# Two adaptive-layernorm transformer layers on one core: GpSimd's weight splits, filler products and the modulation products are moved around the stage passages

## The chip, the cores and the metric

The kernel runs on one core of a Trainium2 chip. The metric is the device time of one execution in microseconds (us), as the median of several runs. TensorE is called PE here, VectorE DVE, ScalarE ACT, GpSimd POOL and SyncE SP, as in the profile.

## What is computed

x is 1024 tokens of 256 channels in float32. Two layers follow each other, and each does this, with its own weights:

```python
mod = (silu(c) @ wmod).reshape(1, 6, 1, -1)          # sa, ca, ga, sb, cb, gb
ga, gb = ((2 * (g >= 0) - 1) * maximum(abs(g), 0.25) for g in (ga, gb))
h = layernorm(x) * (1 + ca) + sa
x = x + ga * attention(h)
h = layernorm(x) * (1 + cb) + sb
x = x + gb * mixture_of_experts(h)
```

Layer 0 has an attention of 32 heads of 8 channels (8 key and value heads) and 16 gated experts plus a shared one; layer 1 has four single-head attentions in a row and 64 squared-relu experts plus shared ones. A router scores the experts for each token (sigmoid of logits, a choice of groups, then of experts) and gives their weights.

## The kernel before

The activations live transposed in SBUF: `xT`, and the normed input of a stage as a sum of two parts, `h_hi` (rounded to the matmul's type) and `h_lo` (the rest). Weights are split in the same way, and a product is made of three matmuls (`three_parts`, L400). The splits of weights are POOL's work: a copy gives the high part, a subtraction the low one.

The program is a row of blocks, and all engines meet between two blocks. In order: `first_load`, `first_norm` (L359), `attention0_heads` (L495), `attention0_output` (L1024), `experts` for layer 0 (L1343), `attention1` (L1848) with a loop over four layers, `experts` for layer 1. Within a block each engine has its own instruction list, written out by hand; it works it off in order and waits on semaphores. So what is queued behind a waiting instruction waits too.

A norm is a `NormPart` (L227), for one half of the tokens (512). PE turns `xT` to tokens (`turn_in`), DVE takes the statistics (`stats`), DVE computes the reciprocal root by three Newton steps in twelve small linked instructions (`invert`, L289 to L303, here called the root chain; its last instruction raises `rstd_ready`), ACT and DVE scale the tokens (`scale_act`, `scale_dve`, `scale_rest`), PE turns them back (`turn_back`), ACT and DVE apply the modulation and make `h_hi` and `h_lo` (`finish_act`, `finish_scale`, `finish_low`).

`first_norm` runs both halves. POOL meanwhile splits the attention weights (`Attention0Weights.split`, L437) and those of the output projection (`Attention0Output.split`, L974). PE makes the modulation products (`Modulation.products`, L125: 24 matmuls with one column each, which show as 48 in the trace), DVE makes six columns of factors from them (`columns`, L138) and raises `mod.ready`; only then does PE turn back. At its end PE runs three filler products (`keep_busy`, L80) whose result nobody reads.

`attention0_output` is the passage from attention to the experts. DVE takes the root chain of half 0 and then the residual (`ao.residual`), ACT scales, PE makes the output products of half 1, turns half 0 back and half 1 in. POOL splits the first two expert units and the router's weights (`exp.split`, `router.split`), which it begins as soon as they have landed.

`experts` for layer 0 opens with the up products of unit 0 (half 0), `begun.turn_back`, the router's logits of both halves, `down(0, 0)`, `turn_scores`, `up(0, 1)`, the modulation products of layer 1, `down(0, 1)`, and `router.turn`, which waits for DVE's choice of experts (`Router.choose`, L1157; its end is `cw_ready`). In the middle of the choice DVE does `times_up(0, 1)`, which needs the result of `up(0, 1)`. PE then goes through the experts. `experts` for layer 1 opens in the same way, without modulation products.

Of the kernel before, what the change touches and what calls it, by code (L numbers as in the profile page):

```python
# [16 lines left out]
D = 256  # L17
# [40 lines left out]
class Chip:  # L58
# [20 lines left out]

    def keep_busy(self, bank, n):  # L80


        for _ in range(n):
            self.nc.tensor.matmul(self.ps[:, bank, :], self.ident[:], self.xT[:, 0, 0:HALF], start=True, stop=True)

# [11 lines left out]
class Modulation:  # L97
# [26 lines left out]

    def products(self, pe, bank):  # L125
        pe.wait_ge(self.act_done, 1)
        pe.wait_ge(self.w_in, 16)
        for m in range(6 * NC):
            for k in range(NC):
                last = self.nc.tensor.matmul(self.chip.ps[:, bank, m:m + 1], self.w[:, k, m * P:(m + 1) * P],  # L130
                                             self.c_act[:, k:k + 1], start=(k == 0), stop=(k == NC - 1))
        last.then_inc(self.mm_done, 1)

# [225 lines left out]
def first_norm(nc, chip, parts, beside, mod):  # L359

    block_of = nc.Block()
    with block_of as block:
        @block.gpsimd
        def _(pool):
            beside.split(pool)

# [44 lines left out]
class Attention0Weights:  # L411
# [24 lines left out]

    def split(self, pool, repq_r, id_r, ident):  # L437
        nc, order = self.nc, Order(pool, self.order_sem)
# [4 lines left out]
        for k in range(NC):  # L443
            order.mark(nc.gpsimd.tensor_copy(self.wd[0][:, k], wide[k]))
        order.link(nc.gpsimd.tensor_copy(self.wv[0][:], v))
        for k in range(NC):
            order.mark(nc.gpsimd.tensor_tensor(self.wd[1][:, k], wide[k], self.wd[0][:, k].bitcast(F32),
                                               ALU.subtract))
# [11 lines left out]
class Attention0:  # L460
# [28 lines left out]

    def split(self, pool):  # L490
        self.weights.split(pool, self.repq_r, self.id_r, self.chip.ident)
        self.output.split(pool, self.nc.gpsimd)


def attention0_heads(nc, chip, att, norm, T_BANKS, M_BANKS):  # L495
# [15 lines left out]
    with ExitStack() as ctx:  # L511
# [433 lines left out]
        def _(pool):  # L945
            pool.wait_ge(att.zeroed, 3)
            for g in range(KV_HEADS):
                pool.wait_ge(score_free, s_place["rep", g][0] + 1)
                if g >= 2:
                    pool.wait_ge(max_free, maxima_of((g - 1) * NH - 1))  # L950
                    pool.wait_ge(score_free, exps_done((g - 1) * NH - 1, STEPS - 1))
                for h in (0, 2, 1, 3):
                    rows = slice(h * QUAD, (h + 1) * QUAD)
                    nc.gpsimd.tensor_copy(kk[g % 2][rows, h, :], krep[rows, g % KREPS, :]).then_inc(att.kk_done, 1)  # L954


# [67 lines left out]
def attention0_output(nc, chip, ao, parts, beside, exp, T_BANKS, M_BANKS):  # L1024
# [4 lines left out]
    with nc.Block() as block:  # L1029
# [7 lines left out]
        @block.gpsimd  # L1037
        def _(pool):
            exp.split(pool)
            for weights in beside:  # L1040
                weights.split(pool)

        @block.tensor
        def _(pe):
            ao.turn(pe, 1, T_BANKS)
            for c in range(NC):
                ao.product(pe, 1, c, M_BANKS)
            parts[0].turn_back(pe)
            ao.done(pe, 1)
            parts[1].turn_in(pe)  # L1050

        @block.vector
# [290 lines left out]
def experts(nc, chip, tag, exp, layer, router, begun, next_parts, beside=(), mod=None, out=None, a=None):  # L1343
# [13 lines left out]
    w_hi, w_lo, w_split, down_mm, E = exp.w_hi, exp.w_lo, exp.w_split, exp.down_mm, exp.n_experts  # L1357
    RINGS = 4
    n = f"e{tag}_"
    with ExitStack() as ctx:  # L1360
# [110 lines left out]
        def _(pe):  # L1471
# [47 lines left out]
            if gated:  # L1519
                begun.turn_back(pe)  # L1520
                router.logits(pe, 0)
                begun.done(pe)
                router.logits(pe, 1)
                down(0, 0)
                router.turn_scores(pe)
                up(0, 1)
                mod.products(pe, router.BANK + 1)
                down(0, 1)
                pe.wait_ge(mod.kept, 1)
                router.turn(pe)  # L1530
            else:
                router.logits(pe, 0)
                begun.turn_back(pe)
                begun.done(pe)
                router.logits(pe, 1)
# [47 lines left out]
        def _(act):  # L1583
# [38 lines left out]
            if gated:  # L1622
# [12 lines left out]
                act_hh(0, 1)  # L1635
                mod.keep(act, router.BANK + 1)
            else:
# [766 lines left out]
```

## Time and profile before

| what | us |
|---|---|
| median of 3 runs | 1146.64 (1145.26 to 1148.6) |
| the profiled execution, its own time | 1144.94 |
| its span, first to last instruction | 1143.1 |
| PE busy | 1054.2 (92%) |
| DVE busy | 805.8 (70%) |
| ACT busy | 603.0 (53%) |
| POOL busy | 213.6 (19%) |

The span's times are us from its first instruction. TensorE has two clock levels here, 2.4 and 1.2 GHz; the profile gives the granted clock of a stretch as a share, 1.00 being 2.4 GHz and 0.50 being 1.2 GHz. The mean over the span is 0.969.

### The profile page before, as it was taken

The numbers are of one execution on the slowest core, as the hardware profiler recorded it, in microseconds if no ns is written. First come the engines' busy times: TensorE is split into PE (matmuls) and PEld (weight loads), VectorE is DVE, ScalarE is ACT, GpSimd is POOL, SyncE is SP. The second block draws the span as 40 slices with busy tenths as digits, with TensorE's granted clock in tenths as the row PEclk, the third lists the DMA queues.
The fourth block names the chain that finished last, engine by engine and source line by source line (L and its number), as shares of the span: only waits on it lengthen the run. The fifth ranks groups of instructions, "written<-read, shape, count | busy, mean of one in ns | idle before, by whom it ended". The sixth has DMA issues, their size and how long they took to land. (4 is left out here: it accounts for less than half of the span.)

```text
span 1143.1 us, 15368 instructions
## 1 busy us (share of the span) xinstructions
PE 1054.2 (92%) x5466; PEld 704.3 (62%) x5466; DVE 805.8 (70%) x1230; ACT 603.0 (53%) x831; POOL 213.6 (19%) x166
## 2 busy tenths in 40 slices
PE   6889899989999998699999899999999979999997
PEld 5443333333333333477888678888888857888886
DVE  7588888888888883655666776483755856777766
ACT  1327767777677678232222255353544336666664
POOL 4200101011010100233545100000000512544430
PEclk7888999999999999779999999999999999999999
DMA  4000000000000000304233010000000103654542
GB/s 140 1 1 1 1 1 1 1 1 1 1 1 1 1 1 1 111 2 167 97 127 103 3 39 20 0 18 0 0 0 1 47 28 83 164 141 138 141 121 68
DMA packets 27656, 50.73 MB, mean 44 GB/s; under 512 B 7216, under 2 KB 14128, under 8 KB 27600
## 3 DMA queue, kind: packets, MB, share of 16 engines
q1 hardware_dynamic: 27600, 49.99, 14.9%
q8 instruction: 34, 0.56, 0.2%
q14 instruction: 22, 0.18, 0.1%
HBM read 48.61 MB, written 1.38 MB: 44 GB/s over the span
## 5 line engine op out<-in xcount | busy, mean ns | idle before, releaser
L893 DVE TENSOR_REDUCE ac_mxp<-ps 128x2 f32<-128x1024 f32 (+1 forms) x337 | 310.9, 962 | 55.9 <-PE ps L702 55.8
L868 ACT ACTIVATE ac_p<-ps 128x1024 f32<-128x1024 f32 x256 | 248.2, 1024 | 72.1 <-PE ps L713 68.7
L702 PE MATMUL ps<-a_kk,ac_qa 64*128 64x512 f32 x512 | 162.9, 474 | 36.4 <-DVE ac_mxp L893 31.5
L702 PEld LDWEIGHTS ps<-a_kk,ac_qa 64*128 64x128 f32 x512 | 68.1, 186 | 150.8 <-DVE ac_mxp L893 120.8
L713 PE MATMUL ps<-ac_qb,a_kk 64*128 64x512 f32 x512 | 136.0, 435 | 3.1 <-ACT ac_p L868 1.4
L727 PE MATMUL ps<-ac_p,a_vall 128*32 128x512 f32 x1024 | 137.0, 608 | 0.1
L1450 DVE TENSOR_TENSOR e_hl<-e_hf,e_hh 128x512 fp32r<-128x512 f32 x96 | 103.1, 1111 | 43.2 <-ACT e_hh L1605 42.5
L954 POOL CAST a_kk<-a_krep 32x1024 fp32r<-32x1024 f32 x32 | 33.2, 1037 | 321.3 <-ACT ac_p L868 292.5
L1707 DVE TENSOR_TENSOR e_hf<-e_t,e_cwb 128x512 f32<-128x512 f32 x96 | 86.3, 925 | 9.3 <-POOL e_hl L1450 8.9
L713 PEld LDWEIGHTS ps<-ac_qb,a_kk 64*128 64x128 f32 x512 | 62.5, 187 | 25.1 <-ACT ac_p L868 11.0
L1589 ACT ACTIVATE a_out<-ps 128x512 f32<-128x512 f32 x68 | 40.7, 599 | 61.2 <-PE ps L406 60.0
L1589 ACT ACTIVATE e_a<-ps 128x512 f32<-128x512 f32 x34 | 20.3, 597 | 92.8 <-PE ps L406 92.8
L1605 ACT ACTIVATE e_hh<-e_hf 128x512 fp32r<-128x512 f32 x96 | 55.6, 621 | 23.6 <-DVE e_hf L1707 23.0
L1338 POOL MEMSET e_zero<- 128x1 f32 x2 | 0.2, 98 | 330.1 <-PE ps L406 239.4
L2092 ACT ACTIVATE b_pth<-ps 128x1024 fp32r<-128x1024 f32 x32 | 32.9, 1028 | 50.0 <-PE ps L1984 50.0
L406 PE MATMUL ps<-h_hi,e_wh 128*128 128x512 f32 x136 | 55.1, 405 | 3.2 <-PEq L1029 3.1
L1492 PE MATMUL ps<-e_hh,b_qkh 128*128 128x512 f32 x136 | 54.7, 402 | 2.7 <-ACT e_hh L1605 2.7
L1694 DVE TENSOR_TENSOR e_t<-e_a,ps 128x512 f32<-128x512 f32 x34 | 23.4, 688 | 46.7 <-PE ps L406 32.6
L1492 PE MATMUL ps<-e_hh,b_qkl 128*128 128x512 f32 x136 | 54.7, 402 | 0.0
L406 PE MATMUL ps<-h_hi,b_qkh 128*128 128x512 f32 x136 | 54.2, 398 | 0.3 <-PEq L1865 0.3
L406 PE MATMUL ps<-h_lo,e_wh 128*128 128x512 f32 x136 | 54.4, 400 | 0.0
L406 PE MATMUL ps<-h_hi,e_wl 128*128 128x512 f32 x136 | 54.4, 400 | 0.0
(259 smaller groups left out, 2149.1 us busy)
## 6 DMA issues: line engine op xcount, KB each, us to landing
e_cwb<-e_cwd SPq DMA_DIRECT2D x64, 256.0 KB, 3.9
e_raw<-in_experts SPq DMA_DIRECT2D x34, 256.0 KB, 2.6
e_cwb<-e_cwd SPq DMA_DIRECT2D x16, 512.0 KB
e_raw<-in_experts SPq DMA_DIRECT2D x17, 384.0 KB, 3.2
mo_w<-in_wmod SPq DMA_DIRECT2D x2, 1536.0 KB, 7.8
x_tok<-in_x SPq DMA_DIRECT2D x2, 512.0 KB, 4.6
out_x<-a_out SPq DMA_DIRECT2D x4, 256.0 KB, 2.3
a_out<-in_rep_k SPq DMA_DIRECT2D x1, 512.0 KB, 8.6
```

What stands on the lines that cost most here:

```text
L406: last = nc.tensor.matmul(pe_out, w(k), m(k), start=(opens and i == 0), stop=(closes and i == n - 1))
L702: last = nc.tensor.matmul(ps[:, bank + i, :], qa[rows, u % 2, j * P:(j + 1) * P], kk[g % 2][rows, h, half * HALF:(half + 1) * HALF], start ...
L713: last = nc.tensor.matmul(ps[:, bank + tile, :], kk[group_of(u)[0] % 2][rows, head_of(pair, tile), kt * P:(kt + 1) * P], qb[rows, u % 2, : ...
L727: last = nc.tensor.matmul(ps[h * QUAD:(h + 1) * QUAD, PVB, :], vall[:, group_of(u)[0], kt, :], probs[:, step % SLOTS, h, :], start=(kt == ...
L868: nc.scalar.activation(probs[:, step % SLOTS, pair::2, :], ps[:, bank:bank + 2, :], ACT.Exp, scale=SCALE).then_inc(score_free, 1)
L893: nc.vector.tensor_reduce(flat[:, p:p + size], ps[:, bank:bank + size, :], AX.X, ALU.max)\
L954: nc.gpsimd.tensor_copy(kk[g % 2][rows, h, :], krep[rows, g % KREPS, :]).then_inc(att.kk_done, 1)
L1450: op(hl[:, ring, :], source, hh[:, ring, :].bitcast(F32), ALU.subtract).then_inc(hl_done, 1)
L1492: return nc.tensor.matmul(chip.ps[:, c * NH + half, :], w[slot][:, WUP + c * P:WUP + (c + 1) * P], h[:, ring, :], start=opens, stop=closes ...
L1589: nc.scalar.activation(a[:, parity, :], chip.ps[:, bank, :], ACT.Silu if gated else ACT.Relu)\
L1605: nc.scalar.activation(hh[:, ring, :], source, ACT.Copy).then_inc(hh_done, 1)
L1707: nc.vector.tensor_tensor(hf[:, ring, :], t[:, t_slot, half, :], cwb[:, cw_slot, half, :], ALU.mult)\
```

## The change

Five things are changed.

1. In `first_norm` POOL makes the high parts of the attention weights as before, then waits for `mod.ready` before the low parts and the three constant copies.
2. `Attention0Output.split` goes from there into the heads block: POOL does it behind the `a_kk` copies of group 1.
3. In `attention0_output` POOL waits for `rstd_ready` of half 0 before any of its splits.
4. Filler products of 256 columns are added: 3 before and 7 behind the turns in `attention0_output`, 5 behind `turn_back` in the layer-1 experts. `keep_busy` gets a width.
5. The modulation products of layer 1 are made in two parts of 12 matmuls: the first right behind the router's logits, ahead of `turn_scores` and `down(0, 0)`, the second behind `up(0, 1)`. They go to bank 1 instead of bank 7, so PE now waits for their copy (`mod.kept`) before `down(0, 1)`, which writes that bank, and no longer behind it.

```diff
-    def keep_busy(self, bank, n):
+    def keep_busy(self, bank, n, width=HALF):
         for _ in range(n):
-            self.nc.tensor.matmul(self.ps[:, bank, :], self.ident[:], self.xT[:, 0, 0:HALF], start=True, stop=True)
+            self.nc.tensor.matmul(self.ps[:, bank, 0:width], self.ident[:], self.xT[:, 0, 0:width], start=True, stop=True)
...
-    def products(self, pe, bank):
+    def products(self, pe, bank, kinds=range(6)):
...
-        for m in range(6 * NC):
+        for m in range(kinds.start * NC, kinds.stop * NC):
...
-        last.then_inc(self.mm_done, 1)
+        if kinds.stop == 6:
+            last.then_inc(self.mm_done, 1)
...
-    def split(self, pool, repq_r, id_r, ident):
+    def split(self, pool, repq_r, id_r, ident, columns_ready):
...
         order.link(nc.gpsimd.tensor_copy(self.wv[0][:], v))
+        pool.wait_ge(columns_ready, 1)
         for k in range(NC):
             order.mark(nc.gpsimd.tensor_tensor(self.wd[1][:, k], wide[k], self.wd[0][:, k].bitcast(F32),
...
-        self.output.split(pool, self.nc.gpsimd)
...
                     nc.gpsimd.tensor_copy(kk[g % 2][rows, h, :], krep[rows, g % KREPS, :]).then_inc(att.kk_done, 1)
+                if g == 1:
+                    pool.wait_ge(att.kk_done, 2 * GQ)
+                    ao.split(pool, nc.gpsimd)
+                    pool.wait_ge(ao.w_split, 1)
...
         def _(pool):
+            pool.wait_ge(parts[0].rstd_ready, parts[0].k + 1)
             exp.split(pool)
...
                 ao.product(pe, 1, c, M_BANKS)
+            chip.keep_busy(T_BANKS[0], 3, D)
             parts[0].turn_back(pe)
             ao.done(pe, 1)
             parts[1].turn_in(pe)
+            chip.keep_busy(T_BANKS[0], 7, D)
...
                 router.logits(pe, 1)
+                mod.products(pe, MOD_BANK, range(0, 3))
+                router.turn_scores(pe)
                 down(0, 0)
-                router.turn_scores(pe)
                 up(0, 1)
-                mod.products(pe, router.BANK + 1)
+                mod.products(pe, MOD_BANK, range(3, 6))
+                pe.wait_ge(mod.kept, 1)
                 down(0, 1)
-                pe.wait_ge(mod.kept, 1)
                 router.turn(pe)
             else:
                 router.logits(pe, 0)
                 begun.turn_back(pe)
+                chip.keep_busy(0, 5, D)
                 begun.done(pe)
...
-                mod.keep(act, router.BANK + 1)
+                mod.keep(act, MOD_BANK)
```

POOL's list from the first norm to the heads block, before (`ap_` are the attention weights, `ao_` those of the output projection):

```order
L445 CAST ap_wv<-ap_w 128x128
L447 ISA
L447 TENSOR_TENSOR ap_wd<-ap_w,ap_wd 128x640 x2
L450 TENSOR_TENSOR ap_wv<-ap_w,ap_wv 128x128
L454 CAST ap_rk_r<-a_out 128x1024
L455 CAST a_id_r<-ident 128x128
L457 CAST a_repq_r<-ap_rq 128x256
L977 CAST ao_wh<-ao_hf 128x512
L978 TENSOR_TENSOR ao_wl<-ao_hf,ao_wh 128x512
L362 UNCONDITIONAL_BRANCH
L944 UNCONDITIONAL_BRANCH
L954 COPY a_kk<-a_krep 32x1024 x32
```

And of the change:

```order
L452 TENSOR_TENSOR ap_wv<-ap_w,ap_wv 128x128
L456 CAST ap_rk_r<-a_out 128x1024
L457 CAST a_id_r<-ident 128x128
L459 CAST a_repq_r<-ap_rq 128x256
L363 UNCONDITIONAL_BRANCH
L945 UNCONDITIONAL_BRANCH
L955 COPY a_kk<-a_krep 32x1024 x8
L982 CAST ao_wh<-ao_hf 128x512
L983 TENSOR_TENSOR ao_wl<-ao_hf,ao_wh 128x512
L955 COPY a_kk<-a_krep 32x1024 x24
```

Two instructions have gone behind eight copies of the next block; the others keep their order, and the new wait stands ahead of the first TENSOR_TENSOR.

PE's list from the last logits of the layer-0 router to the first product of unit 1, before (`r_` is the router, `mo_` the modulation, `e_` an expert unit; L406 on `e_` is an up product, L1492 a down product):

```order
L406 MATMUL ps<-h_hi,r_wl 16x512
L1492 MATMUL ps<-e_hh,e_wh 128x512
L1492 MATMUL ps<-e_hh,e_wl 128x512
L1492 MATMUL ps<-e_hh,e_wh 128x512
L1492 MATMUL ps<-e_hh,e_wl 128x512
L1492 MATMUL ps<-e_hl,e_wh 128x512 x2
L1132 MATMUL ps<-ident,r_sT 128x16 x8
L406 MATMUL ps<-h_hi,e_wh 128x512
```

And of the change:

```order
L407 MATMUL ps<-h_hi,r_wl 16x512
L130 MATMUL ps<-mo_ca,mo_w 128x1 x12
L1140 MATMUL ps<-ident,r_sT 128x16 x8
L1500 MATMUL ps<-e_hh,e_wh 128x512
L1500 MATMUL ps<-e_hh,e_wl 128x512
L1500 MATMUL ps<-e_hh,e_wh 128x512
L1500 MATMUL ps<-e_hh,e_wl 128x512
L1500 MATMUL ps<-e_hl,e_wh 128x512 x2
L407 MATMUL ps<-h_hi,e_wh 128x512
```

The turn of the scores, which DVE's choice waits for, has passed the six down products and stands behind 12 of the modulation's 24 matmuls.

PE's list at the end of `attention0_output`, of the change (L274 turns back, L263 turns in, L84 are fillers):

```order
L407 MATMUL ps<-h_hi,ao_wl 128x512
L84 MATMUL ps<-xT,ident 128x256 x3
L274 MATMUL ps<-ident,a_out 128x128 x8
L263 MATMUL ps<-ident,xT 128x128 x8
L84 MATMUL ps<-xT,ident 128x256 x7
```

Before, the same stretch has the two turns alone.

## Rows read from the trace of the kernel before

**Rows 1.** Windows: us, then busy us (instructions) per engine, PEclk, DMA share, GB/s.

```profile
36.00:92.00 56.00, 46.77 (x158) 24.00 (x158) 39.46 (x49) 19.09 (x24) 8.29 (x8) 0.82 0.00 1
...
513.00:610.00 97.00, 96.46 (x414) 77.28 (x413) 61.37 (x79) 25.88 (x46) 42.05 (x22) 1.00 0.37 126
```

**Rows 2.** Timeline of the first norm: start, duration, engine line op, idle before.

```profile
13.53 7.14 PE L130 MATMUL ps<-mo_ca,mo_w 128*128 128x1 f32 x48
...
14.89 3.03 POOL L447 TENSOR_TENSOR ap_wd<-ap_w,ap_wd 128x640 fp32r<-128x640 f32 x2
...
16.48 1.46 DVE L295 TENSOR_SCALAR lnp_r<-lnp_var 128x8 int32<-128x8 int32 x1
...
22.39 0.17 DVE L302 SCALAR_TENSOR_TENSOR lnp_nm<-lnp_mv,lnp_rs 128x8 f32<-128x8 f32 x1
...
25.29 0.16 DVE L152 TENSOR_TENSOR mod<-mo_t 128x4 f32<-128x4 f32 x1
```

**Rows 3.** Timeline, end of the first norm and start of the heads block.

```profile
28.98 3.65 PE L84 MATMUL ps<-xT,ident 128*128 128x512 f32 x6
...
29.95 2.49 DVE L350 TENSOR_TENSOR h_lo<-ln_hf,h_hi 128x512 fp32r<-128x512 f32 x4
...
32.92 0.47 PE L406 MATMUL ps<-h_hi,ap_wd 128*128 128x512 f32 x1 [0.30 <-PEq L362]
```

**Rows 4.** Timeline of the passage in `attention0_output`.

```profile
470.43 0.16 DVE L295 TENSOR_SCALAR ln_r<-ln_var 128x4 int32<-128x4 int32 x1
...
475.05 0.40 PE L406 MATMUL ps<-h_hi,ao_wl 128*128 128x512 f32 x1
...
477.38 0.25 POOL L1115 TENSOR_TENSOR r_wl<-r_w,r_wh 128x32 fp32r<-128x32 f32 x1
...
478.07 0.16 DVE L302 SCALAR_TENSOR_TENSOR ln_nm<-ln_mv,ln_rs 128x4 f32<-128x4 f32 x1
...
480.35 1.94 PE L273 MATMUL ps<-ident,a_out 128*128 128x128 f32 x8 [4.90 <-ACT a_out L318]
```

**Rows 5.** Timeline, opening of the layer-0 experts up to the second norm half.

```profile
487.06 0.17 DVE L295 TENSOR_SCALAR ln_r<-ln_var 128x4 int32<-128x4 int32 x1 [0.32 <-PEq L1029]
...
489.24 0.16 DVE L302 SCALAR_TENSOR_TENSOR ln_nm<-ln_mv,ln_rs 128x4 f32<-128x4 f32 x1
...
491.98 0.58 ACT L1589 ACTIVATE e_a<-ps 128x512 f32<-128x512 f32 x1
492.63 0.78 ACT L326 ACTIVATE ao_hf<-ps,mod 128x512 f32<-128x512 f32 x1
```

**Rows 6.** Timeline, router and modulation products of the layer-0 experts.

```profile
498.41 0.66 PE L1132 MATMUL ps<-ident,r_sT 16*128 16x16 f32 x8
...
501.91 7.18 PE L130 MATMUL ps<-mo_ca,mo_w 128*128 128x1 f32 x48
...
502.50 0.69 DVE L1694 TENSOR_TENSOR e_t<-e_a,ps 128x512 f32<-128x512 f32 x1
...
507.66 0.29 DVE L1234 TENSOR_TENSOR r_cw<-r_m,r_wi 128x128 f32<-128x128 f32 x1
...
508.95 0.77 PE L1492 MATMUL ps<-e_hh,e_wh 128*128 128x512 f32 x1
...
512.66 0.48 PE L406 MATMUL ps<-h_hi,e_wh 128*128 128x512 f32 x1
```

**Rows 7.** Windows over the modulation products of layer 1.

```profile
501.70:505.00 3.30, 3.30 (x31) 3.26 (x29) 2.98 (x20) 0.63 (x1) 1.08 (x1) 1.00 0.00 0
505.00:508.80 3.80, 3.80 (x21) 3.80 (x21) 2.71 (x20) 0.00 (x0) 0.96 (x2) 0.53 0.00 0
```

**Rows 8.** Timeline of PE, opening of the layer-1 experts.

```profile
934.46 1.09 PE L273 MATMUL ps<-ident,a_out 128*128 128x128 f32 x8 [1.11 <-ACT a_out L313]
938.27 0.44 PE L406 MATMUL ps<-h_hi,r_wh 128*64 128x512 f32 x1 [2.72 <-DVE h_lo L350]
...
942.76 0.71 PE L1132 MATMUL ps<-ident,r_sT 64*128 64x64 f32 x8
```

More of the change, by code:

```diff
@@ L364, in _ @@
         def _(pool):
-            beside.split(pool)
+            beside.split(pool, mod.ready)
         @block.tensor
@@ L488, in load, with split @@
         self.output.load(sp)
-    def split(self, pool):
-        self.weights.split(pool, self.repq_r, self.id_r, self.chip.ident)
-        self.output.split(pool, self.nc.gpsimd)
+    def split(self, pool, columns_ready):
+        self.weights.split(pool, self.repq_r, self.id_r, self.chip.ident, columns_ready)
 def attention0_heads(nc, chip, att, norm, T_BANKS, M_BANKS):
@@ L1357, in experts @@
     w_hi, w_lo, w_split, down_mm, E = exp.w_hi, exp.w_lo, exp.w_split, exp.down_mm, exp.n_experts
-    RINGS = 4
+    RINGS, MOD_BANK = 4, 1
     n = f"e{tag}_"
```

## The prediction

> **What bounds the kernel now.** I read the windows by stage first. Through the layer-0 experts TensorE is busy 96.46 of 97.00 us at a granted clock of 1.00 [rows 1]; what comes earlier or later at the head of such a stage passes to the end one for one. So the passages between the stages are worth a look, and for those I read the timeline.
>
> In the first norm everything hangs on DVE's root chain. Its first instruction, on eight numbers per partition, takes 1.46 us, and it ends at 17.94, where POOL's two subtractions end (14.89 + 3.03 = 17.92) [rows 2]. The chain runs from 16.48 to 22.56. The same twelve instructions with POOL idle run from 487.06 to 489.40, that is 2.34 us [rows 5]. So DVE's small instructions stand behind POOL's large ones. In the passage of attention0_output it is worse: 470.43 to 478.23, 7.80 us, while POOL splits until 477.63 [rows 4]. ACT's scaling waits for that, and PE, whose output products ended at 475.45, sits idle until 480.35 [rows 4].
>
> In the opening of the layer-0 experts the modulation products (501.91 to 508.95) are on PE's path. The clock is 1.00 in their first half and 0.53 in their second [rows 6, 7]: it falls some 3.5 us after they begin, and the down products behind them start at the lower level. In the opening of the layer-1 experts PE idles from 935.55 to 938.27 and then runs twelve products and gets to the turn of the scores 4.49 us later, where twelve at the pace of the layer-0 stage (96.46 / 414 = 0.233 us) are 2.80 [rows 1, 8].
>
> **Part 1, first norm.** POOL's subtractions and copies leave the chain. From 16.48 it then ends at 18.8. From its end to mod.ready (scaling, then the columns) took 25.45 - 22.56 = 2.9 us, which would give 21.7. But the modulation products end at 20.67 [rows 2], and the columns behind them are some 1.2 of those 2.9: 21.9. So mod.ready comes 3.5 us earlier. What follows keeps its length: turn_back, finish, fillers to 32.63, the next block at 32.92 [rows 3]. POOL then does 3.03 us of subtractions and at most 2.3 of the smaller pieces, 21.9 to 27.3; the heads block starts at 29.4, so the weights are ready for it. But the low parts of h (2.49 us in all, 29.95 before, 26.5 now [rows 3]) meet POOL's last pieces. Bounds: nothing, if those are past, to one large piece of 1.46, the longest stall in the rows [rows 2]. I take nothing, since DVE ended before PE's fillers did (32.44 against 32.63) and POOL has 0.8 us of work left by then: **-3.5** (-2.0 to -3.6).
>
> Here the Trainium skill speaks against the change: SBUF — State Buffer, section Who interferes with whom, says that a DVE instruction with two SBUF inputs contends with a GpSimd instruction that reads SBUF, and the subtraction for h_lo has two. By it this term would be up to 1.5 smaller. The rows on the root chain agree that such instructions wait (the first links of it); for this subtraction no row shows it.
>
> **Part 2, the output weights' split** (two instructions, neither longer than the 1.5 of one subtraction in rows 2) goes behind eight copies in the heads block. POOL's next copies wait for the end of unit 1, tens of us later, and its result is wanted only at 456. DVE's work there is maxima read from PSUM. Nothing, at worst 0.5.
>
> **Part 3, passage to the experts.** The root chain ends at 470.43 + 2.34 = 472.8. ACT's four scalings and the step to PE take 480.35 - 478.23 = 2.1, so the tokens could be turned back at 474.9. PE's output products (until 475.3, when the next can issue) and the three fillers are now last. A filler's price: the three of 512 columns took 3.65, at a clock that rose on the way [rows 3], so 0.61 for half the width at most, and by the ratio of turns at the two levels (1.94 for eight at 480.35, 1.09 at 934.46 [rows 4, 8]) 0.34 at least; I take 0.43, three are 1.3 (1.0 to 1.8). Turn_back starts at 476.6 instead of 480.35: 3.75 less. It now runs warm, 1.09 instead of 1.94: 0.85 less. The tail (finish, statistics, low parts on DVE) is unchanged. The seven fillers (3.0) run beside it: turn_back and turn_in end at 478.8, fillers at 481.8, the block at 482.4, so they stay hidden. The residual moves to 473.5 to 476.3 and is off the path. POOL's 7.2 us now run 472.8 to 480.0; their first user is up(0, 0) at 482.4. **-4.6** (-2.8 to -5.2).
>
> The fillers should have PE at 2.4 GHz when the next block opens, where its twelve up products, now at the lower level, would cost 2.8. I put that at nothing: ACT's root-chain wait, scaling and table load come ahead of its first half of the finish, which starts 5.57 after the block's start (492.63 - 487.06 [rows 5]), and none of that is PE's.
>
> **Part 4, modulation products in two parts.** At the upper level 29 weight loads took 3.30 us, so 24 (12 matmuls) take 2.7; at the lower one 21 took 3.80, so 24 take 4.3 [rows 7]. The turn of the scores moves from behind six down products (1.4) to behind the first part (2.7): DVE's choice starts 1.3 later. Times_up(0, 1) in its middle, at 502.50 [rows 6], has to wait for up(0, 1), which now ends at 498.41 - 1.4 + 2.7 + 0.6 + 1.4 + 2.8 = 504.5, so it runs at 504.6, 2.1 later, and cw_ready comes at 507.95 + 2.1 = 510.05. PE: 504.5, second part 2.7, the wait for the copy that bank 1 now forces 0.5, down(0, 1) 1.4: 509.1; it waits for cw_ready until 510.1, turns (0.8) and starts unit 1 at 510.9 instead of 512.66: -1.7. That is with the clock up all through. If it falls once, as now, the run from 508.95 to 512.07 shows the price: 1.6. The first part follows an idle time of 2.6 us and 1.4 us of logits, so I take one fall: **-0.1** (-1.7 to +2.2). POOL's next unit splits start 2 us later, 510 instead of 508, and two of them take 6.7; PE wants the first at 510.9 + 5.6 = 516.5, which covers 3 us more.
>
> **Part 5, layer-1 opening.** Five fillers are 2.15 us (1.7 to 3.05) in a hole of 2.72 [rows 8]. They cost nothing if they fit, 0.3 if not. They replace 4.49 by 2.80 + 0.3 for the gap ahead of the turn: **-1.4** (0 to -1.6). ACT's scores of half 1 are ready by 940.5, before the turn at 941.4.
>
> **Sum.** 3.5 + 0 + 4.6 + 0.1 + 1.4 = 9.6. On the profiled execution, 1144.94: 1135.3. The median of the runs stands 1.7 above that execution, so the forecast is 1137.0. About 0.3% (3.4 us) is what a measurement of this kernel can tell from no change.
>
> **Rivals.**
> - *Clock up throughout.* The halves of the products are too short to bring the clock down. For: the first half of the present ones ran at 1.00 [rows 7]. Part 4 is -1.7: 1135.4. Chance 0.20.
> - *Late choice.* The clock falls in both parts: up(0, 1) and so times_up come 1.6 later, the second part takes 4.3, down and turn run slow, and unit 1 starts at 514.8. Part 4 is +2.2: 1139.3. For: PE idles between the logits; against: busy stretches between the parts are 4.8 us. Chance 0.17.
> - *The residual waits too.* DVE's residual reads PSUM and one SBUF tensor while POOL now splits. If it stands behind POOL as the chain did, its second half ends near 478.3 and turn_in follows late: part 3 loses 2, and with the low parts in part 1 losing 1, 1140.0. The Trainium skill, on the page and section named above, says that an instruction with at most one SBUF input and outside the two-port modes does not contend. By it this rival falls; no row here has a residual beside POOL. Chance 0.06.
> - *The stall is not POOL's.* Then the chain keeps its 6 to 8 us and only parts 4 and 5 are left, less three fillers: about 1145.5. Against: the ends that coincide. Chance 0.03.
> - *Slower: the heads block opens at the lower clock.* Everything behind the first norm shifts by 3.5 us, and from 36 to 92 the clock already falls several times, mean 0.82, so some 20 of 56 us are at 1.2 GHz [rows 1]. If the whole stretch ran there, 36 us more at half speed with PE busy 46.77 / 56 = 0.84 of it cost 36 x 0.5 x 0.84 = 15: 1152. It turns the sign from 23 us more. Against: the work and its waits in that stretch are unchanged. Chance 0.03.
>
> The forecast itself has 0.51.
>
> **Range.** From 1133.0 (clock up, passage at its best, -13.5) to 1141.0 (late choice with parts 1 and 3 at two thirds); beyond it lie the last two rivals and the corners. Faster by over 0.3%: the first four cases, 0.92 after what their corners lose. Within 0.3%: 0.05, most of it the fourth rival. Slower by over 0.3%: 0.03.
>
> **What would show it.** Right: the root chains near 2.4 us in both places; mod.ready near 22; turn_back of the passage near 476.6 less the 3.5, with the fillers directly behind the products; the layer-0 expert block 8.1 us earlier than now; the layer-1 opening 1.4 shorter, no fall of the clock in it. Wrong: root-chain links over 1 us with POOL idle; DVE residuals over 1 us; the heads block longer; the second part of the products ending after cw_ready.

## The result and the profile after

| what | before | after |
|---|---|---|
| median, us (5 runs each on one chip) | 1146.51 (1145.26 to 1148.6) | 1140.71 (1139.75 to 1142.51) |
| the profiled execution's own time, us | 1144.94 | 1139.75 |
| its span, us | 1143.1 | 1138.0 |
| mean granted clock | 0.969 | 0.972 |

The ratio after to before is 0.9956, 95% interval 0.9944 to 0.9968. By the medians the change is faster by 5.8 us, by the ratio by 5.0 (3.7 to 6.4); the forecast was 9.5. Since the stages follow each other, the two traces are compared by their lengths.

| stage, us | before | after | difference |
|---|---|---|---|
| up to the heads block | 32.92 | 28.03 | -4.9 |
| heads, up to the last passage's products | 423.37 | 423.33 | 0 |
| those products to the first product of the experts | 30.77 | 25.80 | -5.0 |
| opening of the layer-0 experts, up to unit 1 | 25.60 | 29.39 | +3.8 |
| unit 1 to the first product of the layer-1 experts | 416.27 | 418.68 | +2.4 |
| from there to the turn of the scores | 13.83 | 12.26 | -1.6 |

Four rows go as forecast or better. The other two, the opening of the layer-0 experts and the stage behind it, give 6.2 us back. From here on part 1 to part 5 are the parts as the prediction numbers them: part 3 is the passage with its ten fillers, part 4 the modulation products in two, part 5 the five fillers in the layer-1 opening. The two pieces of part 4 are called the first and the second part of the products.

**The first norm** after, from the timeline (start, duration, engine, line, operation, idle time before). It answers to [rows 2, 3]:

```profile
11.79 6.86 PE L130 MATMUL ps<-mo_ca,mo_w 128*128 128x1 f32 x48
...
14.83 0.17 DVE L296 TENSOR_SCALAR lnp_r<-lnp_var 128x8 int32<-128x8 int32 x1
...
17.11 0.17 DVE L303 SCALAR_TENSOR_TENSOR lnp_nm<-lnp_mv,lnp_rs 128x8 f32<-128x8 f32 x1
...
20.01 0.16 DVE L153 TENSOR_TENSOR mod<-mo_t 128x4 f32<-128x4 f32 x1
...
20.33 3.04 POOL L449 TENSOR_TENSOR ap_wd<-ap_w,ap_wd 128x640 fp32r<-128x640 f32 x2 [5.84 <-DVE mod L153]
...
24.67 3.04 DVE L351 TENSOR_TENSOR h_lo<-ln_hf,h_hi 128x512 fp32r<-128x512 f32 x4
...
28.03 0.47 PE L407 MATMUL ps<-h_hi,ap_wd 128*128 128x512 f32 x1 [0.58 <-PEq L363]
```

The chain takes 2.45 us instead of 6.08, its first link 0.17 instead of 1.46. POOL's subtractions follow mod.ready directly. It all starts 1.7 us earlier than in the trace of before. Part of that is the clock at the first turns, which was higher in this execution and differs from execution to execution (the products began at 11.79, not 13.53). Another 0.9 us are DVE's two instructions ahead of the chain (`lnp_var`): they took 0.65 and 0.62 us before, with POOL at work, and 0.17 each here. The first of them ran ahead of POOL's copies here, which is the clock's doing again; the second would have stood beside the subtractions, and that is the change's.

That clock decides how much of the gain there is, which the prediction has no term for. With the chain short, mod.ready waits for the modulation products of layer 0. They took 6.86 us here, and 10.24 in the traces of two later versions with the same first norm (products_whole and hidden_no3). Of products_whole:

```profile
13.54 10.24 PE L130 MATMUL ps<-mo_ca,mo_w 128*128 128x1 f32 x48
...
24.83 0.16 DVE L153 TENSOR_TENSOR mod<-mo_t 128x4 f32<-128x4 f32 x1
```

Its chain ends at 18.54, and yet its heads block starts at 32.86, as late as before (32.92). In the other traces with this first norm it starts between 28.00 and 30.15.

**The passage**, to [rows 4]:

```profile
465.66 0.16 DVE L296 TENSOR_SCALAR ln_r<-ln_var 128x4 int32<-128x4 int32 x1
...
467.83 0.16 DVE L303 SCALAR_TENSOR_TENSOR ln_nm<-ln_mv,ln_rs 128x4 f32<-128x4 f32 x1
...
468.23 1.47 POOL L1333 TENSOR_TENSOR e_wh<-e_raw,e_zero 128x768 fp32r<-128x768 f32 x1
...
470.39 1.46 PE L84 MATMUL ps<-xT,ident 128*128 128x256 f32 x6
...
471.55 1.48 POOL L1333 TENSOR_TENSOR e_wh<-e_raw,e_zero 128x768 fp32r<-128x768 f32 x1
...
471.68 1.04 PE L274 MATMUL ps<-ident,a_out 128*128 128x128 f32 x8
...
473.43 3.19 PE L84 MATMUL ps<-xT,ident 128*128 128x256 f32 x14
...
477.16 0.47 PE L407 MATMUL ps<-h_hi,e_wh 128*128 128x512 f32 x1 [0.54 <-PEq L1034]
```

The chain is 2.33 us, the three fillers (six records) take 1.46 and stand directly ahead of the turn, which now takes 1.04 instead of 1.94. The seven run beside DVE and are over 0.5 us before the block's end. The three are on the path: in the trace of the version without them (after_no3, below) the stage in the third row of the table takes 24.66 us instead of 25.80.

**The opening of the layer-0 experts**, to [rows 5, 6]:

```profile
485.60 0.40 PE L407 MATMUL ps<-h_hi,r_wh 128*16 128x512 f32 x1 [2.51 <-DVE h_lo L351]
...
486.54 0.62 PE L407 MATMUL ps<-h_lo,r_wh 128*16 128x512 f32 x1
...
487.38 5.11 PE L130 MATMUL ps<-mo_ca,mo_w 128*128 128x1 f32 x24
492.42 1.03 PE L1140 MATMUL ps<-ident,r_sT 16*128 16x16 f32 x8
...
498.98 0.39 PE L407 MATMUL ps<-h_hi,e_wl 128*128 128x512 f32 x1
...
499.51 0.69 DVE L1704 TENSOR_TENSOR e_t<-e_a,ps 128x512 f32<-128x512 f32 x1 [2.66 <-PE ps L407]
...
504.67 0.29 DVE L1242 TENSOR_TENSOR r_cw<-r_m,r_wi 128x128 f32<-128x128 f32 x1
...
505.02 1.88 PE L1148 MATMUL ps<-ident,r_cw 128*16 128x128 f32 x8 [1.02 <-DVE r_cw L1242]
...
506.55 0.78 PE L407 MATMUL ps<-h_hi,e_wh 128*128 128x512 f32 x1
```

A logit matmul goes from 0.40 to 0.62 us at 486.5, so the clock falls there, before the first part of the products; that part then takes 5.11 us. DVE waits 2.66 us in the middle of its choice for up(0, 1), and PE waits for the choice. The windows of the same stretch (us, busy us and instructions of PE, PEld, DVE, ACT and POOL, granted clock, DMA), to [rows 7]:

```profile
480.00:486.00 6.00, 3.08 (x17) 1.60 (x17) 3.12 (x5) 5.78 (x11) 0.65 (x1) 1.00 0.01 1
486.00:491.00 5.00, 5.00 (x24) 4.27 (x21) 0.00 (x0) 3.33 (x6) 0.70 (x1) 0.55 0.00 0
491.00:497.00 6.00, 6.00 (x24) 5.23 (x25) 2.98 (x14) 0.28 (x1) 0.00 (x0) 0.52 0.00 0
497.00:503.00 6.00, 5.73 (x38) 5.09 (x37) 3.28 (x29) 1.41 (x3) 1.27 (x1) 1.00 0.01 3
503.00:508.00 5.00, 3.98 (x16) 2.53 (x15) 3.08 (x10) 0.00 (x0) 2.88 (x2) 0.56 0.03 7
```

PE is busy without a gap through ten microseconds at 1.2 GHz, and a second fall takes the turn and the start of unit 1. There the first nine matmuls take 3.94 us instead of 2.19, which is 1.8 of the 2.4 us in the fifth row of the table; the rest of that row was not followed.

**The opening of the layer-1 experts**, to [rows 8]: the five fillers end before the idle time does, and no product behind them is slow.

```profile
931.68 2.32 PE L84 MATMUL ps<-xT,ident 128*128 128x256 f32 x10
934.56 0.45 PE L407 MATMUL ps<-h_hi,r_wh 128*64 128x512 f32 x1 [0.56 <-DVE h_lo L351]
...
937.49 0.71 PE L1140 MATMUL ps<-ident,r_sT 64*128 64x64 f32 x8
```

### The profile page after: what moved, and what is told of

The parts are those of the page before. It is cut to its first block and busy times, and to the rows that moved or that the text cites. A ratio compares the mean times of both kernels' runs of the same rounds, so it can differ in the third digit from the quotient of the medians.

```text
span 1138.0 us, 15432 instructions
## 1 busy us (share of the span) xinstructions
PE 1059.7 (93%) x5496; PEld 708.3 (62%) x5496; DVE 797.2 (70%) x1230; ACT 602.9 (53%) x831; POOL 214.4 (19%) x166
## 5 line engine op out<-in xcount | busy, mean ns | idle before, releaser
L1334 POOL TENSOR_TENSOR b_qkl<-e_raw,b_qkh 128x512 fp32r<-128x512 f32 x34 | 53.6, 1576 | 2.7
```

Of the source, the lines that this page charges most:

```text
L1334: nc.gpsimd.tensor_tensor(w_lo[:], raw[:], w_hi[:].bitcast(F32), ALU.subtract).then_inc(self.w_split, 1)
```

## The experiments

Each kernel was timed in five rounds beside the kernel before. The chips differ, so ratios to before are what is compared. The changed kernel itself was timed only in the five runs above; the versions closest to it (turn_first, after_filled, no_second_part) came out near it on other occasions, at 1139.16 to 1140.96. Each version has one trace, of one of its runs. W is the changed kernel with part 4 undone (the first experiment).

### The parts of the change by themselves

**products_whole.** Part 4 undone, all else as changed:

```diff
-                mod.products(pe, MOD_BANK, range(0, 3))
-                router.turn_scores(pe)
                 down(0, 0)
+                router.turn_scores(pe)
                 up(0, 1)
-                mod.products(pe, MOD_BANK, range(3, 6))
-                pe.wait_ge(mod.kept, 1)
+                mod.products(pe, router.BANK + 1)
                 down(0, 1)
+                pe.wait_ge(mod.kept, 1)
                 router.turn(pe)
...
-                mod.keep(act, MOD_BANK)
+                mod.keep(act, router.BANK + 1)
```

> The changed kernel with part 4 alone undone: the modulation products stand whole behind up(0, 1), in bank 7, and turn_scores comes right behind down(0, 0). Theory A, the two parts cost the missing gain: 9 to 10 us under the kernel before (ratio 0.9915 to 0.992), unit 1 of the layer-0 experts starts 25.6 us after the block opens instead of 29.4. Rival B, the loss behind the passage is an accident of the clock and the parts are innocent: 5 to 7 us under the kernel before, as the changed kernel.

Measured: 1136.45 us, ratio 0.9911 (0.9896 to 0.9926). Without part 4 the change gives the forecast's whole gain, 9.5 us, and the opening takes 25.31 us in the trace. So part 4 costs the changed kernel 4.3 us by the medians and 5 by the ratios.

**parts_only.** The kernel before with part 4 alone.

> The kernel before with part 4 alone: products in two parts, bank 1, the wait for the copy ahead of down(0, 1). Theory A: 3.5 to 6 us slower than the kernel before (ratio 1.003 to 1.005), turn_scores 3 us or more later after the logits, unit 1 at 28 to 30 after the block opens. Rival B: within 1.5 us of the kernel before.

Measured: 1147.5 us against 1145.92, ratio 1.0014 (1.0005 to 1.0023). Part 4 loses 1.6 us, between the two forecasts, and less than the 4.3 that it costs in the changed kernel. In the trace the opening is 27.68 us; the first part takes 2.93, and the clock falls behind it, 12.9 us into the block. So part 4 costs more beside the other parts, which had to be explained.

**first_norm_only.** The kernel before with parts 1 and 2 alone.

> The kernel before with parts 1 and 2 alone: POOL's low splits behind mod.ready, the output weights' split in the heads block. Theory A: 3.5 us under the kernel before by the products' end, up to 5 where the clock is up at the first turns. Rival B: 5 us, all of what the changed kernel shows at the head of the heads block. Either: heads block of unchanged length.

Measured: 1142.25 us, ratio 0.9968 (0.9956 to 0.9981), 3.7 us less than before. In its trace the passage (30.80), the opening (25.60) and the layer-1 opening (13.81) are as before, and the heads block starts at 28.41. That execution was the shortest of its seven and had the clock up at the first turns, as the changed kernel's.

**whole_no_fillers.** W without its 15 fillers: the three `keep_busy` lines go.

> products_whole without any of the 15 fillers; both POOL waits stay. Theory A: the passage keeps most of its gain, since three fillers stand on its path (1.3 us back) and the turns may run at the lower clock (0.8 lost); the layer-1 opening loses its 1.5. In all 7.5 to 9 us under the kernel before. Rival: the fillers carry the passage, and without them it gains under 3: 6 us or less under the kernel before.

Measured: 1135.25 us, ratio 0.9912 (0.9891 to 0.9932), the same as W with them and more than either forecast. In the traces the layer-1 opening is 13.71 us without and 12.26 with the five; the passage is 25.28 without the ten, and 24.62 to 25.80 with them. No gain from the ten shows in the passage that they are in.

### What makes the two parts dear

**turn_first.** The changed kernel, `router.turn_scores(pe)` ahead of the first part.

> The changed kernel with the turn of the scores ahead of the first part of the products instead of behind it. Theory A (what makes cw_ready late is that times_up stands in the middle of the choice and waits for up(0, 1), which ends late; the position of the turn is covered): the turn comes 3.5 us earlier, DVE waits longer ahead of times_up, cw_ready and unit 1 stay within 0.7 us, 1140 to 1141.5. Theory B (the late turn of the scores holds the choice up): cw_ready follows the turn and comes 2 to 3.5 us earlier: 1137.2 to 1138.7.

Measured: 1140.96 us (1134.43 to 1143.39), ratio 0.9957 (0.9939 to 0.9974): no different from the change, as theory A has it. The traced execution, though, is one of the short ones (1136.22), with an opening of 26.17 us: in it the first part ran at 2.4 GHz, and the clock fell only behind it. The turn is early, and DVE waits 5.38 us for up(0, 1) instead:

```profile
487.61 0.94 PE L1140 MATMUL ps<-ident,r_sT 16*128 16x16 f32 x8
...
497.31 0.69 DVE L1704 TENSOR_TENSOR e_t<-e_a,ps 128x512 f32<-128x512 f32 x1 [5.38 <-PE ps L407]
...
502.47 0.29 DVE L1242 TENSOR_TENSOR r_cw<-r_m,r_wi 128x128 f32<-128x128 f32 x1
```

```profile
488.48:491.10 2.62, 2.62 (x26) 2.62 (x24) 2.21 (x11) 1.27 (x3) 0.00 (x0) 1.00 0.00 0
```

From the start of times_up to that of r_cw it is 5.16 us here, in the changed kernel (499.51 to 504.67) and in the kernel before [rows 6]. So with the parts the choice ends 5.16 behind times_up, whatever the turn does, and times_up goes with the end of up(0, 1). Everything that PE does between the logits and the end of up(0, 1) is on the path.

**no_first_part** and **no_second_part.** The changed kernel without one `mod.products` line or the other. Each leaves half of the columns of layer 1's modulation uncomputed, so only its time is of use.

> The changed kernel without the first part of layer 1's modulation products: the shift, scale and gate columns of the first norm of layer 1 are not computed. Theory A (all of the first part lies on the path, through up(0, 1), times_up and cw_ready): unit 1 starts earlier by the 2.7 to 5.1 us that the 12 matmuls take, by its clock, 1135.5 to 1138. Theory B (cw_ready has another source, or DVE's choice is the bound as soon as the first part is gone): less than 2 us, 1139 to 1140.7.

> The changed kernel without the second part of layer 1's modulation products: the columns of the second norm of layer 1 are not computed. Theory A (the second part stands beside DVE's choice, which is later): PE idles 2.7 us longer ahead of the turn and unit 1 starts at the same time, 1140 to 1141. Theory B (the second part is on the path, or its one-column matmuls are what brings the clock down for unit 1): 1.5 to 3 us less, 1137.7 to 1139.2.

Measured: 1132.66 us, ratio 0.9881 (0.9859 to 0.9903) without the first part; 1139.68, ratio 0.9932 (0.9913 to 0.9952) without the second. The first is on the path and costs 8 us, more than the 5.1 that it lasts and more than theory A had. In the traces the opening is 4.8 us shorter (24.62); the profiled execution took 1135.87, over the median. The second's interval overlaps the change's: its price is between nothing and some 5 us, and in its trace the opening is no shorter (30.96), with PE idle 2.00 us ahead of the turn. The windows of the kernel without the first part:

```profile
479.16:488.60 9.44, 6.52 (x31) 4.00 (x32) 5.58 (x18) 6.83 (x12) 1.25 (x1) 1.00 0.01 4
488.60:495.50 6.90, 6.76 (x22) 4.84 (x21) 2.97 (x14) 2.90 (x6) 0.10 (x1) 0.51 0.00 0
```

The clock falls 9.5 us into the block with no modulation product in it. So in the changed kernel these products are hit by the fall and don't start it. Whether they lengthen it is open: it lasts 6.8 us here and 10.2 in the changed kernel. In other traces a fall starts 2.4 to 5.5 us after such products begin (3.4 in the kernel before), and no experiment tells whether they have a part in those.

**after_filled.** Nine more fillers where PE idles ahead of the logits of half 1:

```diff
+                chip.keep_busy(0, 9, D)
                 begun.done(pe)
                 router.logits(pe, 1)
                 mod.products(pe, MOD_BANK, range(0, 3))
```

> The changed kernel with nine more fillers of 256 columns in the opening of the layer-0 experts, between the logits of half 0 and those of half 1, where PE idles 2.5 us. Theory A (the idle time ahead of the logits of half 1 starts the fall of the clock, and the first part of the modulation products then runs at 1.2 GHz): the fillers take 9 x 0.25 = 2.2 us and fit, the first part takes 2.7 instead of 5.11 us, up(0, 1) ends some 3.8 us earlier, cw_ready comes near 23.5 us after the block's start instead of 27.5, unit 1 starts 4 to 5.5 us earlier: 1135 to 1137. Theory B (the single-column products bring the clock down by themselves, whatever ran before): the clock falls inside or behind the first part, the opening gets at most 1.5 us shorter: 1139.2 to 1140.7.

Measured: 1139.16 us (1135.39 to 1144.76), ratio 0.9946 (0.9928 to 0.9964). The time is theory B's, but the trace does not decide between the two.

```profile
483.26 4.05 PE L84 MATMUL ps<-xT,ident 128*128 128x256 f32 x18
...
488.52 2.84 PE L130 MATMUL ps<-mo_ca,mo_w 128*128 128x1 f32 x24
491.30 1.03 PE L1140 MATMUL ps<-ident,r_sT 16*128 16x16 f32 x8
...
499.38 0.69 DVE L1705 TENSOR_TENSOR e_t<-e_a,ps 128x512 f32<-128x512 f32 x1 [3.66 <-PE ps L407]
```

```profile
481.00:491.00 10.00, 10.00 (x61) 7.98 (x62) 2.71 (x4) 8.44 (x14) 1.32 (x1) 1.00 0.00 1
491.30:498.00 6.70, 6.70 (x23) 5.47 (x23) 2.97 (x14) 0.49 (x2) 0.00 (x0) 0.51 0.01 2
```

The fillers ran at 1.00. They take 0.45 us each, as the five in the layer-1 opening do (2.32 us for five), and not the 0.25 of the forecast, so the nine last 4.05 us, more than the idle time of 2.51, and put the logits of half 1 back by 1.0. The first part then takes 2.84 us instead of 5.11: with the idle time filled it ran at 2.4 GHz, as theory A has it. But the clock fell right behind it, 13.5 us into the block, and stayed down for 6.8 us, through the turn (1.03, where 0.66 is the duration at 2.4 GHz [rows 6]), the down products and half of up(0, 1), and fell again at 23.7. With that the opening takes 29.28 us, 0.1 less than the change's. PE was busy for 10.00 of 10.00 us ahead of the fall, so idle time is not needed for one.

**after_5_only, after_no7, after_no3.** The changed kernel without the ten fillers in `attention0_output`, without the seven, and without the three:

```diff
                 ao.product(pe, 1, c, M_BANKS)
-            chip.keep_busy(T_BANKS[0], 3, D)
             parts[0].turn_back(pe)
             ao.done(pe, 1)
             parts[1].turn_in(pe)
-            chip.keep_busy(T_BANKS[0], 7, D)
```

> The changed kernel without the ten fillers in attention0_output, so that the block behind it opens at 1.2 GHz as the kernel before did. Theory A (the two parts cost 4.3 us here and 1.6 on the kernel before because the block now opens at 2.4 GHz and the clock then falls on the first part, 9 us in): the opening of the layer-0 experts takes some 27.7 us as in the parts alone, 1138 to 1139. Theory B (the ten fillers have no part in it): 1140 to 1141.3, with the opening near 29.4.

> The changed kernel without the seven fillers behind the turns in attention0_output; the three ahead of them stay. Theory A (what costs is that PE is kept busy right up to the block's end, so that the block opens at 2.4 GHz and falls on the first part): the opening is as without all ten, 25.6 us, 1135.5 to 1136.5. Theory B (the three that stand ahead of turn_back count as much): half of the 5 us stays, 1137.5 to 1139.

> The changed kernel without the three fillers ahead of turn_back in attention0_output; the seven behind the turns stay. Theory A (the seven set the clock of the opening): 1140 to 1141, less up to 1.3 for the path through turn_back, so 1139 to 1141, opening near 29. Theory B (any of the fillers gone brings the fall off the first part): 1135.5 to 1137.

Measured:

| version | median, us | ratio (interval) | first part, us | opening, us |
|---|---|---|---|---|
| the change | 1140.71 | 0.9956 (0.9944 to 0.9968) | 5.11 | 29.39 |
| without the ten | 1135.66 | 0.9914 (0.9899 to 0.9930) | 2.73 | 25.56 |
| without the seven | 1135.10 | 0.9905 (0.9890 to 0.9919) | 2.73 | 26.31 |
| without the three | 1135.69 | 0.9908 (0.9896 to 0.9921) | 2.73 | 26.39 |

Each gives back some 5 us, and with that the whole loss. For the first that is more than either forecast had; the second is near theory A's figure, the third is theory B's. The timeline and windows of the version without the ten:

```profile
487.78 2.73 PE L130 MATMUL ps<-mo_ca,mo_w 128*128 128x1 f32 x24
...
497.18 0.69 DVE L1702 TENSOR_TENSOR e_t<-e_a,ps 128x512 f32<-128x512 f32 x1 [2.67 <-PE ps L407]
...
502.35 0.29 DVE L1240 TENSOR_TENSOR r_cw<-r_m,r_wi 128x128 f32<-128x128 f32 x1
...
503.49 0.48 PE L407 MATMUL ps<-h_hi,e_wh 128*128 128x512 f32 x1
```

```profile
480.00:486.00 6.00, 4.77 (x22) 3.11 (x21) 3.54 (x8) 5.48 (x10) 0.00 (x0) 0.88 0.00 1
486.00:491.00 5.00, 4.61 (x38) 3.88 (x38) 0.33 (x1) 4.03 (x7) 1.35 (x1) 1.00 0.00 0
491.00:497.00 6.00, 6.00 (x22) 4.76 (x22) 2.98 (x14) 0.88 (x2) 0.00 (x0) 0.72 0.00 0
497.00:503.00 6.00, 4.59 (x34) 3.85 (x33) 5.01 (x36) 0.81 (x2) 1.55 (x2) 1.00 0.00 0
```

The block opens at 1.2 GHz (its first products take 0.63 us until 481.4), the clock rises, and it is at 1.00 through the first part. It falls later, for 3.4 us at 0.63 a matmul (491.6 to 495.0) where the change has 10 us. The version without the three also opens at 2.4 GHz, like the change, and has no loss: its fall comes 14.6 us into the block. So it isn't the level at which the block opens. What the traces show, one of each version, is that with all ten the fall lands ahead of the first part and lasts 10.2 us, and that with any group of them gone it comes behind the first part, 13.2 to 14.6 us into the block, and lasts 3.4. The ten alone do not settle it: the traced execution of turn_first has them all, its fall came 13.9 us into the block, and it took 1136.22.

**whole_5_only.** W without the same ten fillers.

> The products whole, and of the fillers only the five in the layer-1 opening, which shortened that by 1.45 us in the traces. Theory A (the ten in attention0_output are not needed and bring the clock's fall in the opening of the layer-0 experts forward, which is where the 1.45 us went): 1134 to 1135.2. Theory B (the clock's falls come where they come, and the fillers are worth nothing in sum): 1135.5 to 1137.

Measured: 1136.1 us (1132.24 to 1136.72), ratio 0.9905 (0.9886 to 0.9923), W's time. With the products whole the ten neither help nor harm in the time, as theory B has it. In the traces the opening is 23.96 us in both versions of W without them and 25.31 with them, where the clock is down for 3.4 us from the logits of half 1 on.

### Versions that might beat both

**silu_early.** W, with ACT's table load and the modulation's input moved to `attention0_output`:

```diff
             ao.keep_hi(act, lambda dst, src: nc.scalar.activation(dst, src, ACT.Copy), 1, T_BANKS)
+            chip.warm_up(ACT.Silu)
+            mod.activate(act)
...
                 begun.scale_act(act)
-                chip.warm_up(ACT.Silu)
-                mod.activate(act)
```

> The products whole again (as in the kernel at 1136.45), and ACT loads the Silu table and makes the modulation's input in attention0_output, where it is idle, instead of at the head of its list in the opening of the experts. Theory A (the idle time of PE between the two halves of the logits is ACT's: root-chain wait, scaling, table load, unit 0, finish): logits of half 1 and all behind them come 1.3 us earlier, 1135.2. Theory B (the hole is DVE's, its finish and low parts): nothing, 1136.5. Above 1137.5 if the table load delays ACT's work at the end of attention0_output.

Measured: 1137.19 us, ratio 0.9919 (0.9897 to 0.9941). The idle time ahead of the logits of half 1 went from 2.51 to 1.04 us, as theory A has it, but the 24 products behind took 7.53 us where W's took 5.41: the clock fell inside them. The time did not move, as theory B has it, though for another reason than theory B gave.

**after_5_silu.** The same edit on the change without the ten fillers.

> The changed kernel without the ten fillers (1135.66) and with ACT's Silu table load and the modulation's input in attention0_output. Theory A (PE's remaining 1.6 us of idle time between the logits is ACT's chain, and the clock's fall stays behind the first part): 0.8 to 1.4 us less, 1134.3 to 1134.9. Theory B (what comes earlier meets the fall of the clock earlier, as the 1.4 us did in the kernel with the whole products): 1135.5 to 1137.

Measured: 1136.01 us (1132.68 to 1137.67), ratio 0.9911 (0.9895 to 0.9928). No gain again; the opening was 24.98 us in the profiled execution and 25.56 without the edit, and the runs differ by more than that.

**hidden** and **hidden_no3.** silu_early with the products' first part in place of the seven fillers; then also without the three:

```diff
-            chip.keep_busy(T_BANKS[0], 7, D)
+            mod.products(pe, T_BANKS[0], range(0, 3))
...
-                mod.products(pe, router.BANK + 1)
+                mod.products(pe, router.BANK + 1, range(3, 6))
```

> As silu_early, and the first 12 modulation matmuls take the place of the seven fillers in attention0_output, the second 12 stay behind up(0, 1). The choice of experts is then behind by nothing, and PE has 2.7 us less on its path at 2.4 GHz. Theory A (PE's products are the last of what unit 1 waits for with the products whole, by 1.2 us, then cw_ready is): 1.2 us less than silu_early, 1134, less up to 1.3 if the 12 matmuls at 1.2 GHz (5.1 us instead of the fillers' 3.2) end after DVE in attention0_output. Theory B (cw_ready alone sets unit 1): the same as silu_early or up to 1.3 slower.

> The version with the first 12 modulation matmuls in attention0_output, without the three fillers ahead of the turn there. Theory A (they stand on the path for 1.46 us at the lower clock, and the turn behind them is not worth more by it): 0.5 to 1.4 us less than the version with them, 1132.8 to 1133.7. Theory B (DVE's tail is bound by ACT, which is ready no earlier): the same, 1134.2.

Measured: 1134.18 us, ratio 0.9910 (0.9892 to 0.9929), and 1133.10, ratio 0.9884 (0.9863 to 0.9905). Their openings are the shortest, 22.41 and 21.98 us, since PE is then done before the choice is. Both medians are theory A's, but by the ratio hidden is no different from W. hidden_no3 is the fastest version that computes everything: 13 us less than before, 7 or 8 less than the change. Against W its lead is 3 us, and their intervals overlap.

## Why the prediction missed

Its size was wrong and its direction right: 1137.0 forecast, 1140.71 measured, a gain of 5.8 instead of 9.5. The step that failed is part 4, the price of the modulation products in two parts. That 1140.71 lies just within the stated 1141.0 is luck, since that bound was worked out from another course: parts 1 and 3 at two thirds, where both gave all that was forecast.

- **Part 1 and part 2** (-3.5 and 0): 3.7 us by themselves. Right in the median, though it depends on the clock during layer 0's products, as shown above, and of the 4.9 us of the trace some 1.7 are that clock's. The contention that the Trainium skill, SBUF — State Buffer, section Who interferes with whom, speaks of is there: the four subtractions for h_lo took 3.04 us beside POOL, 2.49 without. The block waits 0.58 instead of 0.30 us behind PE's fillers, so 0.3 of it reached the path, not the 1.5 of the rule's bound. The first link of the chain, which the prediction names as an example of that rule, is not one: it reads one tensor (`lnp_var`). Links that read two did wait before, as this one in the passage:

```profile
472.17 1.68 DVE L300 TENSOR_TENSOR ln_r<-ln_r,ln_var 128x4 f32<-128x4 f32 x1
```

- **Part 3** (-4.6): the passage is 5.0 shorter. The turn stands 1.52 us behind the start of the last product instead of 5.30, 3.8 earlier against 3.75 forecast. DVE's residuals took 0.75 us each while POOL split, so that rival fell, as the rule of the Trainium skill has it that the prediction names there (SBUF — State Buffer, section Who interferes with whom: at most one SBUF input). But "I put that at nothing" of the fillers' effect on the block behind was the first half of the error: it asked only what the higher clock at the opening could gain, and not what the fillers do to the fall that comes later.
- **Part 4** (-0.1): the step that failed. It priced the first part at 2.7 us, from the half that ran at 2.4 GHz, with "I take one fall" at 1.6. Measured from the block's start, up(0, 1) was to end at 504.5 - 487.06 = 17.4 and ended at 22.2. The 4.8 us are all clock: the last logits 0.3, the first part 2.4, the turn 0.4, the six down products 1.3 and the first two matmuls of up(0, 1) 0.4. Its price for a part at the lower level, 4.3, was short too: 5.11. The second fall then took the turn (1.88 instead of 1.04) and the start of unit 1. With part 4 undone the same kernel measured 1136.45, where the forecast's sum without its part 4 gives 1137.1.
- The rival *late choice* had the mechanism (times_up waits for up(0, 1), the choice for times_up), but priced at +2.2: it has the clock fall in both parts, with the first at 4.3 instead of 2.7, and leaves the turn, the down products and up(0, 1) at 2.4 GHz, so that up(0, 1) ends 1.6 later. The trace shows the fall before the first part and 4.8 at the end of up(0, 1).
- **Part 5** (-1.4): 1.57 in the trace, no fall behind the fillers. Right. On its own in time it isn't shown: W with and without all 15 fillers measures the same.

The mechanism that the runs show: part 4 puts 2.7 us of PE's work ahead of what the choice waits for. At 2.4 GHz that is covered or nearly (1135.1 to 1135.7 with the parts and fewer fillers; 1136.1 for W with the five alone). At 1.2 GHz nothing covers it. With the ten fillers in the passage, worth nothing measurable themselves, the fall came onto it in the trace of the changed kernel, and taking any group of them out gave the time back. Without those fillers the parts cost 1.6 us on the kernel before and nothing measurable on the changed one; without the parts the fillers cost nothing measurable; together they cost 4.3 to 5 us.

What stays open is what sets the moment and the length of a fall, and so in what way the fillers move it. In traces of versions with nearly the same work in the opening it came 8.1 us (W) to 14.6 us (after_no3) into the block and lasted 3.4 to 13.6 us, and the runs of one kernel spread over up to 9.4 us (after_filled).

## What to carry to other kernels

Where a trace shows the clock falling once in a stage, price new PE work on that stage's path at both levels, with everything up to the next wait, and let the range reach to the dear one: here 2.7 us of products put the end of up(0, 1) back by 7.2 us (from 15.0 to 22.2 us into the block), 4.8 of them by the clock. Fillers are not free even where they end before the wait does: with and without them the clock fell at other places in the block behind, so they are measured by the whole time, one group at a time. And a change made of parts is taken apart both ways, each part alone and each part left out: the one alone cost 1.6 and the same one in company 4.3.

## What the runs showed of the hardware

- Twelve matmuls of one column with their weight loads take 2.73 us at the granted clock of 1.00 and 5.11 at 0.50 to 0.55; parts in whose course the clock changed took 2.84 to 3.14.
- A busy PE does not keep the clock up: in after_filled PE was busy for 10.00 of 10.00 us at 1.00 (the last 2.5 of them with one-column products), and then for 6.70 of 6.70 us at 0.51; in the changed kernel the clock stayed at 0.52 through 6.00 us with PE busy for 6.00.
- The same 24 products with one column in the first norm take 6.17 to 7.25 us in most traces and 10.24 in three of them, by the clock.
- DVE's small linked instructions take 0.16 us with POOL idle and up to 1.68 beside its splits, while the residual, with one operand in PSUM, took 0.75 beside them.
